# Edge stage of a graph network: ScalarE carries the last step's sums ahead of the edge network's activations

**Profile.** One profiled execution on the slowest core, in us unless ns is written; L12 is line 12 of the kernel. 1 busy time (PEld: TensorE's weight loads), 2 busy tenths in 40 slices (PEclk: granted clock), 3 DMA queues, 4 the chain that ended last, 5 costly groups with the idle time before them and its releaser, 6 DMA issues.

```text
span 1627.2 us, 24654 instructions
## 1 busy us (share of the span) xinstructions
PE 1442.1 (89%) x8774; PEld 860.2 (53%) x8774; DVE 1161.6 (71%) x1635; ACT 992.4 (61%) x2000; POOL 921.6 (57%) x762
## 2 busy tenths in 40 slices
PE   5938999998999999999788888878888888887998
PEld 3626658873888488847543233323333333334887
DVE  7887649972999299928856666766767776675655
ACT  6347548862888288828456655656656666565443
POOL 4155758888888887887454544554555554453100
PEclk9869999999999999999899999999999999999999
DMA  9355592786548676351656666665667675675431
GB/s 324 115 225 169 162 349 30 250 309 206 157 150 304 186 256 243 109 180 24 188 185 211 211 200 212 213 214 189 219 202 224 217 222 193 211 219 187 157 104 52
DMA packets 91603, 316.56 MB, mean 195 GB/s; under 512 B 23754, under 2 KB 25988, under 8 KB 80859
## 3 DMA queue, kind: packets, MB, share of 16 engines
q1 hardware_dynamic: 45832, 202.57, 33.2%
q0 software_dynamic: 45648, 112.41, 26.7%
HBM read 378.96 MB, written 77.16 MB: 280 GB/s over the span
## 4 chain that ended last, share of the span: by engine, by line
PE 64%; DVE 20%; issue 7%; another core or an unknown queue 4%; DMA 2%; ACT 2%; POOL 0%; DVEq 0%; SPq 0%; ACTq 0%; POOLq 0%
PE pair L1599 28%; DVE arena L1049 11%; PE pair L1741 7%; PE pair L1761 5%; PE pair L1636 5%; DVE arena L1044 3%; PE pair L1855 3%; PE pair L1866 3%; PE pair L1653 3%; PE pair L1758 2%; PE pair L1590 2%; PE pair L1703 1%; ACT arena L1227 1%; PE pair L1807 1%
## 5 line engine op out<-in xcount | busy, mean ns | idle before, releaser
L1916 POOL DMA_INDIRECT sorted_edges<-arena x311 | 464.5, 1494 | 111.9 <-issue 97.7
L1953 POOL DMA_INDIRECT arena<-node_table,arena x352 | 335.4, 953 | 320.9 <-DVE arena L1049 222.8
L910 DVE TENSOR_TENSOR weights_hl<-arena,weights_hl 128x1024 fp32r<-128x1024 f32 x342 | 405.1, 1221 | 61.3 <-ACT weights_hl L1242 49.5
L1242 ACT ACTIVATE weights_hl<-arena 128x1024 fp32r<-128x1024 f32 x342 | 351.9, 1059 | 45.5 <-PE pair L1599 45.0
L1599 PE MATMUL pair<-weights_hl,rows_hl 128*128 128x512 f32 x1368 | 324.5, 394 | 4.7 <-ACT weights_hl L1242 3.0
L1049 DVE TENSOR_TENSOR arena<-pair,arena 128x768 f32<-128x768 f32 x352 | 318.5, 945 | 0.0
L1599 PEld LDWEIGHTS pair<-weights_hl,rows_hl 128*128 128x128 f32 x1368 | 250.9, 188 | 69.6 <-DVE weights_hl L910 10.1
L1044 DVE TENSOR_TENSOR arena<-pair,arena 128x512 f32<-128x512 f32 x176 | 120.2, 683 | 206.7 <-PE pair L1741 139.3
L1741 PE MATMUL pair<-arena 64*128 64x512 f32 x704 | 215.8, 678 | 51.8 <-DVE arena L1049 40.4
L1761 PE MATMUL pair<-arena 128*32 128x256 f32 x2112 | 175.2, 385 | 52.2 <-issue 34.4
L1403 ACT ACTIVATE arena<-pair 128x512 f32<-128x512 f32 x176 | 105.5, 599 | 121.1 <-remote 92.3
(11 more groups left out here) (292 smaller groups left out, 1553.7 us busy)
## 6 DMA issues: line engine op xcount, KB each, us to landing
arena<-in_w SPq DMA_DIRECT2D x73, 2048.0 KB
arena<-in_w SPq DMA_DIRECT2D x85, 1024.0 KB
sums<-arena SPq DMA_DIRECT2D x88, 512.0 KB
other_down<-in_w SPq DMA_DIRECT2D x8, 1024.0 KB
arena<-in_v SPq DMA_DIRECT2D x16, 512.0 KB, 4.7
pair_rows<-arena SPq DMA_DIRECT2D x1, 5934.0 KB
arena<-pair_rows SPq DMA_DIRECT2D x23, 256.0 KB
arena<-node_table,arena POOLq DMA_INDIRECT x352
```

Source lines behind the costliest of these rows:

```text
L910: v.tensor_tensor(out=part[s][:, 1], in0=by_chunk(n)[4], in1=part[s][:, 0].bitcast(F32), op=ALU.subtract).then_inc(v_low, 1)
L1242: a.activation(out=part[s][:, 0], in_=cols, func=ACT.Copy).then_inc(a_high, 1)
L1916: g.indirect_dma_start(out=sorted_edges, out_offset=bass.IndirectOffsetOnAxis(ap=slot_i[:, j:j + 1], axis=0), in_=er[:, j, :], in_offset=N ...
L1953: g.indirect_dma_start(out=row, out_offset=None, in_=table, in_offset=bass.IndirectOffsetOnAxis(ap=senders[:, i:i + 1], axis=0)).then_inc( ...
```

**Old kernel.**

- median of three runs: 1633.95 us
- the profiled execution's own time: 1629.16 us
- its span: 1627.2 us
- TensorE, busy: 1442.1 us (89%)
- VectorE, busy: 1161.6 us (71%)
- ScalarE, busy: 992.4 us (61%)
- GpSimd, busy: 921.6 us (57%)
- chain that ended last, by engine: PE 64%, DVE 20%, issue 7%

**Computes.**

```python
h = edge_feats                                   # 40000 x 8
for W in (W_mlp1, W_mlp2, W_mlp3):               # 8x64, 64x64, 64x64
    h = SILU_2MOM * silu(h @ W / sqrt(W.shape[0]))
tpw = h @ W_mlp4 / 8                             # 40000 x 512
w1, w2, w3, w4 = split(tpw, 4, axis=-1)
s0, s1 = x0[sender], x1[sender]
p1 = w1 * s0 * y0
p2 = (w2 * s0)[:, :, None] * y1[:, None, :]
p3 = w3[:, :, None] * s1 * y0[:, None, :]
p4 = w4 * einsum('eum,em->eu', s1, y1) / sqrt(3)
msg0 = segment_sum(concat([p1, p4]), receiver)
msg1 = segment_sum(concat([p2, p3]), receiver)
```

**Modification.** ScalarE's loop over the steps does the carry of the last step ahead of the step's activations; it did the activations first. The other engines' lists and all semaphores stay as they are.

```diff
             picks_of(0)
             for s in range(STEPS + 1):
+                if s:
+                    carry(s - 1)
                 for r, layer in mlp_gaps[s] if s < STEPS else []:
                     mlp_function(r, layer)
-                if s:
-                    carry(s - 1)
                 if s + 1 < STEPS:
                     picks_of(s + 1)
```

**After the run.** The edit cost 3.5% of the run time.

The changed kernel took 1693.62 us (median of ten runs, 1682.81 to 1715.13) where the kernel before took 1634.76 us beside it: a ratio of 1.0347, with an interval of 1.0301 to 1.0394. The ratio compares fast runs alone; four of the ten runs of the changed kernel, from 1704.58 us up, were slow ones and count in its median only. The kernel was forecast between 1622 and 1672 us, and came out above that, with a loss of about 59 us. The profiled execution took 1699.17 us.

The account below looks back on a forecast made before the run. The prediction took TensorE to bound the edge stage. To 1634 us it added at most 9 us of new waits for activations and took off 3 us of waits for kept sums: 1640 us, between 1622 and 1672.

Parts of the forecast that it names:

- What bounds the stage: Edge stage, 88 steps of about 7.4 us: TensorE bounds it, its longest waits being 40.4 us for VectorE's messages.
- Which deadline moves: Edge stage: activations, wanted at TensorE's next network products, move behind the carry; kept sums are wanted only at its next sums.
- when the activations are done: Each edge step: 1.04 + 0.95 = 2.0 us after the last sums, 2.3 us if the semaphores take some tenths.
- a new wait: TensorE at the network products: zero to 0.1 us in a tight step, at most 9 us over 88 steps.
- The terms for ScalarE's own work: Each edge step on ScalarE: 1.04 us for the carry's second half and 0.95 us for two activations.
- the signal: Semaphores between the last sums, ScalarE and TensorE: some tenths of a microsecond, making 2.0 us into 2.3 us.
- The other side: Edge stage: unfinished picks make activations 0.5 us late in nearly every step, 44 us, 1678 us; slower by over 1%: 0.32.
- waits for VectorE would shrink: TensorE in the edge stage: its waits for VectorE shrink by part of the new wait of at most 9 us.

**Why the prediction was wrong.**

**The main cause.** The change put the second half of the carry ahead of the network's activations, and that half can't start before the last sums of the step have signalled. TensorE's next network products wait for those activations, and they now waited 153.9 us in the edge stage, where activations had held TensorE up for 0.7 us before. Moving only that second half back behind the activations brought the kernel to 1.0034 of the time before (1599.25 us against 1594.55), while the change, timed on another chip, stood at 1.0461 (1666.65 against 1590.2). Having ScalarE only wait for the last sums, with no work moved, brought it to 1.0229 (1.0165 to 1.0293; 1627.13 us against 1594.55). So about half of the loss is the wait alone, and the rest comes when the second half's copy and scaling stand behind it too.

**What bounds the stage: right in part.** TensorE was named as the bound. It was busy for 545.1 of the 650 us before, but VectorE's multiplications alone made 26.6 + 7.9 = 34.5% of the stage's chain. In the changed kernel ScalarE was busy for 414.5 of 725 us and waited for TensorE in most of the rest, while TensorE waited for ScalarE's activations: the two engines set the step together.

**Which deadline moves: right.** The prediction said that the activations would now end behind the last sums, and that TensorE wants them only eight weight products later.

**The step that failed: when the activations are done.** They were put at 2.0 to 2.3 us after the last sums, against 2.26 us of weight products, a new wait of at most 0.1 us a step and 9 us in all. In one step of the changed kernel, they were done 1174.22 + 0.61 - 1169.24 = 5.6 us after the sums' drawn end, and TensorE waited 3.73 us. The terms for ScalarE's own work were right: 1173.74 - 1172.68 = 1.06 us for the copy and its scaling, about 1.1 us for two activations. The term that was mis-sized is the signal, taken as some tenths of a microsecond behind the drawn end of the sums; it came 3.4 us behind. The whole stage shows the same. In 46 of its first 86 steps the second copy began over 1.5 us after the sums' drawn end, and at the products that follow them TensorE waited 141.6 of the 153.9 us. In the 32 steps in which the copy began within 0.5 us, as the prediction had it, TensorE waited 4.7 us in all. A matmul's end is modelled in these profiles, and an idle engine that waits for it shows when its signal came. The trace of the kernel before had this in plain sight, in ScalarE's waits in the edge stage (line, releaser, total us, times, longest):

```profile
ACT arena L1403 <- remote: 92.3, 37, 3.7
ACT arena L1332 <- remote: 75.8, 16, 7.6
ACT arena L1334 <- remote: 44.8, 12, 5.9
```

There the copies (L1403) waited up to 3.7 us on a signal that no row of TensorE explains. Before, that lateness fell on a carry whose result TensorE wanted a whole step later, and TensorE waited 13.4 us for the kept sums in the whole stage. The change led it into the shorter of the two deadlines.

**The other side was seen, for the wrong reason.** The prediction's rival, 1678 us, had ScalarE late because its picks were unfinished when the sums end. In the step above ScalarE was idle for 3.27 us ahead of the second copy: it was waiting, not late, and it was idle there in 84 of the first 86 steps. The chance of 0.32 for slower had only that rival behind it; that it pointed the right way was luck. The step of the kernel before in which the prediction had read ScalarE as late because of its picks begins with the same wait. The sums are drawn as ended at 1105.14 us; the copy came at 1108.84, and the picks only behind it:

```profile
1108.84 0.60 ACT L1403 ACTIVATE arena<-pair 128x512 f32<-128x512 f32 x1 [3.71 <-remote]
...
1109.90 1.80 ACT L1391 ACTIVATE arena<-arena 128x32 f32<-128x32 bf16 x8
```

**That waits for VectorE would shrink: right, but too small to help.** TensorE's waits for messages fell from 40.4 to 2.5 us and those for kept sums from 13.4 us to none, and still its waits in the stage rose from 100.0 to 157.5 us.

**The clock was left out of the sum.** After a pause of 3.73 us TensorE's granted clock fell to 0.50, the 1.2 GHz level, and the 24 sums of the next step are drawn with 2.79 us and not 1.48. Over 900 to 1400 us the mean went from 0.95 to 0.84. The Trainium skill, "TensorE: Matmul & The Clock Gate", section "HAM oscillation — how this bites in real kernels", describes a loop in which pauses, there for DMA, between short bursts of matmuls throw the clock down again each time round; the trace agrees, with 0.50 behind the pause. How much of the 59 us this is stays open. TensorE's whole drawn busy time rose by only 1459.0 - 1442.1 = 16.9 us. Two orders of ScalarE's work, the change (1.0461) and the change with the picks ahead of the activations as well (1.0861), stood 63.6 us apart at the same granted clock of 0.89, on two chips that differ by 0.3%; a loss of that size needs no lower clock.

**What is not settled** is why TensorE's signals come late, and whether its matmuls truly end later than they are drawn or only their signals do. It was not tried in a run of its own.

**What to carry to other kernels.**

Before an operation is moved behind a wait, look for who waits for what stands after it: half of the carry ahead of the activations cost 0.3% where it waited for the first sums alone, and the whole of it, with the wait for the last sums, 4.6% on another chip. Take the moment at which a matmul's result is available from the start of an idle engine that waits for it, and not from the drawn end of the matmul; an unnamed releaser in front of an idle engine can be such a signal, as it was here. Where one operation ends in a short deadline and another in a long one, give the late signal to the long one.

**What the runs showed of the hardware that was not expected.**

TensorE's completions can reach the other engines more than 3 us after the drawn end of its matmuls, several almost at once: ScalarE and VectorE, waiting for work drawn as ended at 1169.24 us and as begun at 1169.17 us, went on at 1172.68 and 1172.84. In the rows shown this happened at the full clock; at the lower level the copy began 0.07 us after the drawn end (1180.44 and 1180.51 us). The stage bears this out. Among the 84 steps of the changed kernel in which ScalarE was idle ahead of the second copy, the copy began a median 3.3 us after the drawn end in the 55 steps whose last sums ran at 2.4 GHz, and 0.07 us in the 29 at 1.2 GHz. Thus the step drawn at the full clock was not the faster one of the two here: from the network products to the copy of the second bank it took 1172.68 - 1165.64 = 7.0 us, and the step at half the clock 1180.51 - 1174.88 = 5.6 us. The first has eight more products to do, drawn with 0.72 us, which does not make up for it. The row that the first begins with:

```profile
1165.64 0.72 PE L1696 MATMUL pair<-arena 64*128 64x128 f32 x8
```

The chips also differed: the kernel before took 1634.76 us where the change was first timed, and 1594.55 and 1590.2 us on the two chips of the experiments. The change cost 3.5% on the first and 4.6% on the last.
